# Eight experts over all tokens replaced by two experts per token, with rows routed through DRAM

**Trace summary.** How to read it: one execution, slowest core, us unless ns; L and a number is a source line. 1 busy time by engine, 2 the same in 40 slices (tenths; PEclk the granted TensorE clock), 3 DMA queues, 4 the chain that set the end, 5 groups by cost and what they waited for, 6 DMA issues and landing times.

```text
span 495.8 us, 10264 instructions
## 1 busy us (share of the span) xinstructions
PE 463.5 (93%) x3473; PEld 357.2 (72%) x3473; DVE 369.2 (74%) x701; ACT 393.1 (79%) x763; POOL 244.9 (49%) x369
## 2 busy tenths in 40 slices
PE   2589999999999999999999989998999999999993
PEld 1377777777777777777777766876788888888882
DVE  2586777777777778778777884769869868976886
ACT  4637887787878887878777889897989998998991
POOL 7645524554676867797663130535234423342323
PEclk9998999999999999999999999999999999999998
DMA  3454354433224333432432007311100720072010
GB/s 111 129 146 129 82 146 113 114 82 107 70 66 129 111 83 65 119 80 61 128 109 65 1 1 116 81 44 42 42 2 1 142 50 2 25 131 38 0 44 21
DMA packets 33803, 37.53 MB, mean 76 GB/s; under 512 B 4108, under 2 KB 26552, under 8 KB 33752
## 3 DMA queue, kind: packets, MB, share of 16 engines
q1 hardware_dynamic: 33720, 36.88, 29.5%
q0 software_dynamic: 32, 0.00, 0.0%
HBM read 27.36 MB, written 9.50 MB: 74 GB/s over the span
## 4 chain that ended last, share of the span: by engine, by line
PE 82%; DVE 5%; ACT 4%; issue 2%; DMA 2%; POOL 2%; SPq 1%; POOLq 0%; DVEq 0%; ACTq 0%
PE bank L342 16%; PE bank L354 15%; PE bank L471 14%; PE bank L493 12%; PE bank L434 11%; PE bank L413 3%; PE bank L453 2%; DVE negmax L899 2%; PE bank L522 1%; PE bank L509 1%; PE bank L420 1%; DMA x<-L_attn_x 1%; ACT probs L642 1%; PE bank L539 1%; ACT kstack L604 1%
## 5 line engine op out<-in xcount | busy, mean ns | idle before, releaser
L899 DVE TENSOR_REDUCE negmax<-bank 128x2 f32<-128x512 f32 x256 | 169.7, 685 | 64.9 <-PE bank L434 64.2
L642 ACT ACTIVATE probs<-bank 128x512 f32<-128x512 f32 x256 | 144.6, 597 | 28.5 <-PE bank L471 27.1
L471 PE MATMUL bank<-qstack,kstack 128*128 128x256 f32 x512 | 121.6, 321 | 1.2 <-DVE negmax L899 0.8
L434 PE MATMUL bank<-kstack,qstack 96*128 96x256 f32 x512 | 106.5, 293 | 3.6 <-DVE negmax L899 1.7
L471 PEld LDWEIGHTS bank<-qstack,kstack 128*128 128x128 f32 x512 | 78.4, 190 | 35.2 <-ACT probs L642 20.1
L354 PE MATMUL bank<-kstack,w2h 128*128 128x512 f32 x256 | 100.7, 396 | 2.3 <-DVE probs L810 2.3
L604 ACT ACTIVATE kstack<-bank,vecs 128x512 fp32r<-128x512 f32 x128 | 87.9, 687 | 0.0
L434 PEld LDWEIGHTS bank<-kstack,qstack 96*128 96x128 f32 x512 | 81.2, 196 | 7.5 <-issue 3.8
L999 POOL TENSOR_TENSOR probs<-probs 128x512 f32<-128x512 f32 x27 | 42.7, 1582 | 86.6 <-DVE probs L810 86.6
L798 DVE TENSOR_TENSOR kstack<-probs,kstack 128x512 fp32r<-128x512 f32 x64 | 59.8, 947 | 16.0 <-ACT kstack L604 15.3
L493 PE MATMUL bank<-probs,vones 128*18 128x256 f32 x1024 | 67.8, 382 | 1.0 <-ACT probs L642 1.0
(11 more groups left out here) (128 smaller groups left out, 691.0 us busy)
## 6 DMA issues: line engine op xcount, KB each, us to landing
qk_parts<-parts SPq DMA_DIRECT2D x16, 512.0 KB, 2.9
kstack<-gate_weights SPq DMA_DIRECT2D x32, 256.0 KB, 5.4
qstack<-qk_parts SPq DMA_DIRECT2D x48, 128.0 KB
kstack<-qk_parts SPq DMA_DIRECT2D x192, 32.0 KB
w_raw<-L_ffn_W SPq DMA_DIRECT2D x16, 256.0 KB, 3.5
out<-probs SPq DMA_DIRECT2D x8, 128.0 KB, 1.8
x<-L_attn_x SPq DMA_DIRECT2D x1, 896.0 KB, 5.4
x<-L_attn_x SPq DMA_DIRECT2D x1, 128.0 KB, 2.3
```

Of the source, the lines that this page charges most:

```text
L434: mm = nc.tensor.matmul(row_bank(mid, h)[:, i * SEQ:i * SEQ + SEQ], q[0:BIAS_ROW, h // GH, i * P:i * P + P], k[0:BIAS_ROW, h, :], start=Tr ...
L471: mm = nc.tensor.matmul(st_bank[n % 3][:, i * SEQ:i * SEQ + SEQ], kstack[main % 3][:, head, i * P:i * P + P], qstack[main % 3][:, head // ...
L642: nc.scalar.activation(probs[:, n % NP].rearrange("p i t -> p (i t)"), st_bank[n % 3][:], ACT.Exp, scale=SCALE).then_inc(exp_done, 1)
L899: nc.vector.tensor_reduce(negmax[mid % 2][:, h, :], row_bank(mid, h)[:].rearrange("p (i t) -> p i t", i=QT), AX.X, ALU.max, negate=True).t ...
```

**Timings so far.**

| | us |
|---|---|
| median of 3 runs | 496.43 |
| range of these runs | 496.39 to 497.02 |
| profiled execution, its own time | 497.94 |
| span of its profile | 495.8 |
| PE busy in the span | 463.5 |
| ACT, DVE, POOL busy | 393.1, 369.2, 244.9 |

**Task.**

```python
x = x + attn(layernorm(x))                        # 16 heads of 8; the block adds its own input too
n = layernorm(x)
x1 = layernorm(n + attn2(n)) * g1 + be1
gate_probs = softmax(x1 @ Wg + bg)                # 8 experts
topk_p, topk_i = top_k(gate_probs, 2)
comb = sum(one_hot(topk_i, 8) * (topk_p / topk_p.sum()))
h = gelu(einsum('bsd,edf->bsef', x1, W1) + b1)    # W1: 8 x 128 x 512
y = einsum('bsef,efd->bsed', h, W2) + b2          # W2: 8 x 512 x 128
x = x + layernorm(x1 + einsum('bse,bsed->bsd', comb, y)) * g2 + be2
```

**Patch.** Each token's row is written to DRAM twice, once for each of its two experts, at a row computed from the count of earlier tokens with that expert. POOL does this by indirect DMA, 128 rows at a time, 32 in all. Then 39 blocks of 128 rows are fetched by indirect DMA, each holding rows of one expert (32 full blocks plus at most 7 for the remainders). PE transposes the block, reads the expert's number into a register, and multiplies with the rows stationary and the expert's weights as the moving side; the biases come in by one more matmul for each direction. The result is scaled by the token's share and written to DRAM by indirect DMA at the token's place. At the end both rows of each token are read back and summed with x1 on PE. The attention pipeline keeps its order; the weights are loaded and split two chunks to a step instead of one, and the region for the slots in DRAM is filled with empty rows during attention.

```diff
+TOP = 2
+NBLK = TOP * TOKENS // P + EXPERTS - 1
...
+NG, NY, NX, NALT, AHEAD = 8, 4, 3, 7, 4
...
+        GATE_TILES = [slice(0, 12), slice(12, 14), slice(14, 16)]
...
-                def up(n, c):
-                    tb, e, k = n // EXPERTS, n % EXPERTS, FC * n + c
-                    if c == 0:
-                        pe.wait_ge(x1_split, tb + 1)
-                    if k >= NH:
-                        pe.wait_ge(gelu_done, k - NH + 1)
-                    elif k == 0:
-                        pe.wait_ge(exp_done, HEADS * TASKS)
-                        pe.wait_ge(combT_taken, EARLY)
-                    f = slice(c * P, c * P + P)
-                    for i, (w, v) in enumerate(((w1h, x1h), (w1l, x1h), (w1h, x1l))):
-                        mm = nc.tensor.matmul(h_bank[k % NH][:], w[:, e, f], v[tb % 2], start=(i == 0), stop=(i == 2))
-                    mm.then_inc(h_ready, 1)
-                def down(n, c):
-                    e, k = n % EXPERTS, FC * n + c
-                    if c == 0 and n >= 2:
-                        pe.wait_ge(y_taken, n - 1)
-                    if c == 0 and n == 1:
-                        pe.wait_ge(pv_taken, PASSES * TASKS)
-                    pe.wait_ge(h_split, k + 1)
-                    for i, (w, v) in enumerate(((w2h, hh), (w2l, hh), (w2h, hl))):
-                        mm = nc.tensor.matmul(y_bank[n % 2][:], w[:, e, c, :], v[k % NS], start=(c == 0 and i == 0),
-                                              stop=(c == FC - 1 and i == 2))
-                    if c == FC - 1:
-                        mm.then_inc(y_ready, 1)
...
+                def load_expert(k):
+                    if k < NBLK:
+                        if k == 0:
+                            pe.wait_ge(table_ready, 1)
+                        chosen[k] = pe.value_load(expert_of[0:1, k:k + 1], min_val=0, max_val=EXPERTS - 1)
+                def turn_x(k):
+                    if k >= NBLK:
+                        return
+                    pe.wait_ge(xg_in[k % NG], 16 * (k // NG + 1))
+                    if k >= 2:
+                        pe.wait_ge(xl_done, k - 1)
+                    nc.tensor.transpose(xt_bank[k % 2][:, 0:P], xg[k % NG][:, 0:D], ident[:]).then_inc(xtr_done, 1)
+                def up(k):
+                    if k >= NBLK:
+                        return
+                    e = chosen[k]
+                    if k == 0:
+                        pe.wait_ge(ones_set, 1)
+                        pe.wait_ge(b_in, 32)
+                    if k >= 2:
+                        pe.wait_ge(gelu_done, k - 1)
+                    nc.tensor.matmul(h_bank[k % 2][:], ones_rows, b1_rows[:, e, :], start=True, stop=False)
+                    pe.wait_ge(xh_done, k + 1)
+                    for w, v in ((w1h, xh), (w1l, xh)):
+                        nc.tensor.matmul(h_bank[k % 2][:], v[k % NX], w[:, e, :], start=False, stop=False)
+                    pe.wait_ge(xl_done, k + 1)
+                    nc.tensor.matmul(h_bank[k % 2][:], xl[k % NX], w1h[:, e, :], start=False, stop=True).then_inc(up_done, 1)
+                def turn_h(k):
+                    if not 0 <= k < NBLK:
+                        return
+                    pe.wait_ge(gelu_done, k + 1)
+                    if k == 1:
+                        pe.wait_ge(index_ready, 3)
+                        pe.wait_ge(table_ready, 1)
+                    if k >= 2:
+                        pe.wait_ge(hl_done, k - 1)
+                    for c in range(FC):
+                        mm = nc.tensor.transpose(ht_bank[k % 2][:, c * P:c * P + P], hs[k % NX][:, c * P:c * P + P], ident[:])
+                    mm.then_inc(htr_done, 1)
+                def down(k):
+                    if not 0 <= k < NBLK:
+                        return
+                    e = chosen[k]
+                    if k >= 2:
+                        pe.wait_ge(y_done, k - 1)
+                    to = y_bank[k % 2][:, 0:D]
+                    nc.tensor.matmul(to, ones_rows, b2_rows[:, e, :], start=True, stop=False)
+                    pe.wait_ge(hh_done, k + 1)
+                    for c in range(FC):
+                        for w in (w2h, w2l):
+                            nc.tensor.matmul(to, hh[k % NX][:, c * P:c * P + P], w[:, e, c, :], start=False, stop=False)
+                    pe.wait_ge(hl_done, k + 1)
+                    for c in range(FC):
+                        mm = nc.tensor.matmul(to, hl[k % NX][:, c * P:c * P + P], w2h[:, e, c, :], start=False, stop=(c == FC - 1))
+                    mm.then_inc(down_done, 1)
...
+                def add_up(q):
+                    if q == 0:
+                        pe.wait_ge(gelu_done, NBLK)
+                    if q >= 2:
+                        pe.wait_ge(unit_ready, q - 1)
+                    to = h_bank[q % 2][:].rearrange("p (i d) -> p i d", i=BT)
+                    tiles = slice(q * BT, q * BT + BT)
+                    nc.tensor.matmul(to, ident[:], rows[:, tiles, 0:D], start=True, stop=False)
+                    pe.wait_ge(y_back[q], 16)
+                    nc.tensor.matmul(to, ident[:], y_rows[:, tiles, 0, :], start=False, stop=False)
+                    nc.tensor.matmul(to, ident[:], y_rows[:, tiles, 1, :], start=False, stop=True).then_inc(sum_ready, 1)
...
+                count_spots(2)
+                load_expert(0)
+                turn_x(0)
+                turn_x(1)
+                for k in range(NBLK + 2):
+                    load_expert(k + 1)
+                    up(k)
+                    turn_x(k + 2)
+                    turn_h(k - 1)
+                    down(k - 2)
+                for q in range(QUARTERS):
+                    add_up(q)
...
+                sp.wait_ge(up_done, NBLK)
+                for i in range(NY):
+                    sp.wait_ge(y_sent[i], 16 * len(range(i, NBLK, NY)))
+                for q in range(QUARTERS):
+                    src = y_dram.rearrange("(p i k) d -> p i (k d)", p=P, k=TOP)[:, q * BT:q * BT + BT]
+                    sp.dma_start(y_rows[:, q * BT:q * BT + BT].rearrange("p i k d -> p i (k d)"), src).then_inc(y_back[q], 16)
+                for q in range(QUARTERS):
+                    sp.wait_ge(y_out_ready, q + 1)
+                    sp.dma_start(out_tiles[:, q * BT:q * BT + BT, :], xf[q]).then_inc(stored, 16)
+                sp.wait_ge(stored, 16 * QUARTERS)
...
+                def take_x(k):
+                    if k >= NBLK:
+                        return
+                    act.wait_ge(xtr_done, k + 1)
+                    if k >= NX:
+                        act.wait_ge(up_done, k - NX + 1)
+                    nc.scalar.activation(xh[k % NX], xt_bank[k % 2][:, 0:P], ACT.Copy).then_inc(xh_done, 1)
+                def gelu(k):
+                    if k >= NBLK:
+                        return
+                    act.wait_ge(up_done, k + 1)
+                    if k >= NX:
+                        act.wait_ge(htr_done, k - NX + 1)
+                    nc.scalar.activation(hs[k % NX], h_bank[k % 2][:], ACT.Gelu).then_inc(gelu_done, 1)
+                def take_h(k):
+                    if not 0 <= k < NBLK:
+                        return
+                    act.wait_ge(htr_done, k + 1)
+                    if k >= NX:
+                        act.wait_ge(down_done, k - NX + 1)
+                    nc.scalar.activation(hh[k % NX], ht_bank[k % 2][:], ACT.Copy).then_inc(hh_done, 1)
+                def take_y(k):
+                    if not 0 <= k < NBLK:
+                        return
+                    act.wait_ge(down_done, k + 1)
+                    if k >= NY:
+                        act.wait_ge(y_sent[k % NY], 16 * (k // NY))
+                    nc.scalar.activation(ys[k % NY], y_bank[k % 2][:, 0:D], ACT.Identity, scale=xg[k % NG][:, SHARE:SHARE + 1]).then_inc(y_done, 1)
+                def unit(q):
+                    act.wait_ge(rstd2_ready, q + 1)
+                    for i in range(BT):
+                        last = nc.scalar.activation(xf[q][:, i, :], h_bank[q % 2][:, i * D:i * D + D], ACT.Identity,
+                                                    scale=rstd2[:, 0, i:i + 1], bias=rstd2[:, 1, i:i + 1])
+                    last.then_inc(unit_ready, 1)
...
+                gate_exps(2)
+                take_x(0)
+                take_x(1)
+                for k in range(NBLK + 2):
+                    gelu(k)
+                    take_x(k + 2)
+                    take_h(k - 1)
+                    take_y(k - 2)
+                for q in range(QUARTERS):
+                    unit(q)
...
+                def gate_alt(part):
+                    tiles = GATE_TILES[part]
+                    dve.wait_ge(x1row_ready, tiles.stop // QT)
+                    for i in range(tiles.start, tiles.stop):
+                        if i >= NALT:
+                            dve.wait_ge(alt_sent[i % NALT], 16 * (i // NALT))
+                        nc.vector.tensor_copy(alt[i % NALT][:, SHARE:ROW], tags[:, 1, i, :])
```

(222 more changed lines are left out.)

372 lines of the change are left out of this document (155 added, 217 removed).

**Forecast.** PE was taken to bound the kernel in the expert stage. The terms 496 - 31 + 46 + 8 gave 519 us; the forecast was 517 us, 475 to 565 us in 8 of 10 cases, slower by over 0.2% at 0.71.

**Effect.** Slower: a run takes 4.7% more time than it did.

| | before | after |
|---|---|---|
| median, us | 496.43 (five runs, 496.14 to 500.23) | 520.44 (five runs, 519.99 to 525.15) |
| ratio, with its 95% interval | | 1.047 (1.0436 to 1.0505) |
| profiled execution's own time, us | | 525.15 |
| its span, us | 495.8 | 523.3 |
| PE busy, us | 463.5 | 432.8 |

The profiled execution is the longest of the five; the other four had spans of 518.2 to 518.7 us.

The account below looks back on a forecast made before the run.

Parts of the forecast that it names:

- PE would save in the expert stage: Expert stage on PE: arithmetic cut to a third but in smaller pieces; 39 blocks take 148 us, 31 us saved.
- A block was put at 3.8 us: Expert stage: PE's time for one block of 128 rows, including 0.2 us for reading the expert's number.
- the short float32r matmul: Expert blocks on PE: 13 matmuls of 128 columns, 0.18 us each from the nearest rows, 2.3 us a block.
- 0.12 us as the rival: Expert blocks on PE: short float32r matmuls at 0.12 us instead of 0.18 us, making a block 3.1 us.
- The stage before was put at 179 us: Expert stage before the change: 768 matmuls of 512 columns on PE, 179 us, ending near 480 us.
- The 0.2 us for reading the expert's number: Each expert block: reading the expert's number into a register in PE's own order adds 0.2 us.
- POOL and ACT would not bound the stage: Expert stage: ACT needs about 2 us and POOL two indirect DMAs a block, so neither bounds it.
- 24 of POOL's sends come ahead of the last task's norm and hold it back: Before the last task's norm: POOL issues 24 indirect sends at 1 to 1.2 us, 24 to 29 us from about 298 us.
- the first block starts near 346 us: Start of expert work: after sends and some 20 us of further steps, near 346 us instead of 300, 46 us lost.
- the end costs 22 us against 14 us before, 8 us lost: After the last block: DRAM round trip, three float32 matmuls per quarter, norms on four engines; 22 us against 14, 8 lost.
- The way to the other side: Short matmuls at 0.12 us or sends under 1 us: blocks of 3.0 us, kernel 480 us; faster by over 0.2%: 0.27.

**Why the prediction was right in its number and wrong in its terms.**

**The main cause.** The routed experts need 68.5 us less of PE (118.4 us instead of 186.9 us), but PE goes 59.7 us longer without expert work before them, and the kernel runs 31.0 us longer after them: 22 us lost. Another 5.4 us of the profile's difference lie in the attention part before. Before, expert work started 4.7 us after POOL began the norm of the second last attention task, beside the last task's tail. After, no block can be fetched until the last row's slot is known and every row has been sent, and that took 64.3 us. The largest part that a run isolates is POOL's issuing of the 32 sends, each an indirect DMA that writes 128 rows: with all of them left out (and so no result computed) the stretch took 37.8 us and the kernel 493.36 us, 0.7% under the kernel before; with half left out 45.1 us and 501.53 us, against 520.44 us. The 37.8 us that remain are the chain of the last task's norm, gate, counts and table up to the first fetch. The 31.0 us at the end weigh more than the 26.6 us of the sends; only 7 us of them were isolated, and no run took the rest away.

**That PE would save in the expert stage: right, and mis-sized.** A block was put at 3.8 us, 148 us for 39. It took 2.93 us, and the stage 118.4 us. The term that failed is the short float32r matmul, 13 to a block, taken from rows of other shapes at 0.18 us, with 0.12 us as the rival (3.8 us lies between the two sums of 4.1 and 3.3 us); it starts every 0.11 us. The stage before was put at 179 us and was 186.9 us. The 0.2 us for reading the expert's number did not show: PE had no idle time between blocks. That POOL and ACT would not bound the stage held: between 400 and 420 us they were busy 13.8 and 11.1 us of 20.

**That 24 of POOL's sends come ahead of the last task's norm and hold it back: right as a fact, wrong as the reason.** They ran from 310.4 to 340.6 us at 1.26 us each, a little over the 1 to 1.2 us assumed. But with the sends moved behind the last norm the kernel took 520.28 us, the same. What counts here is how many POOL issues before the first fetch, not in which order.

**That the first block starts near 346 us: too early by 19 us**, 5 us of which is the later attention part of that execution. Missed were POOL's four additions of 4.9 us and the stalled conversion of the indices ahead of the first send, at 310.4 and not at 298 us, and the last counts on PE, 7.0 us at the granted clock of 0.50, the lower level of 1.2 GHz (an estimate from the first counts at full clock gives 3.7 us).

**That the end costs 22 us against 14 us before, 8 us lost: it is 39.7 us against 8.7 us, 31.0 us lost.** Both sides were off: before, PE's last expert matmul ended at 487.15 us of 495.8 us. The trip of the results to DRAM and back takes 7.5 us; with the closing reads made early, from another tensor, the stretch from PE's last block to POOL's drain shrank from 29.0 to 22.0 us. The rest is four quarters of norms handed between PE, DVE, POOL and ACT, about 4 us each, and 6.8 us in which nothing is left but POOL's drain: 10.46 us long, against 1.21 us in the kernel before, which issues no indirect DMA.

So 30 us too much for the blocks stood against 19 us too little for the routing and 18 us too little for the end, and 517 us (the sum written out gave 519 us) came out close to 520.44 us. The direction came out right, but not by the balance that was given: the stretch before the first block was to cost more than PE saves by itself, 46 us against 31 us. Measured, it costs 59.7 us (65 us with the later attention part) against 68.5 us saved; only with the 31.0 us at the end is the kernel slower. That the number is so close is luck: the misses cancel. The way to the other side, short matmuls at 0.12 us and sends under 1 us, came true in its first half only: its blocks of 3.0 us are what was measured.

**What a send's record covers.** For a DMA that POOL generates, the Trainium skill ("Perfetto Trace Analysis", "DMA Instruction — SWDGE (GPSIMD)") says that the record ends when the last descriptor is written, and not when the data have moved. This trace agrees: the last send's record ends at 360.4 us, and POOL's next instruction, the first fetch, which waits for the data, starts at 362.6 us.

**What to carry to other kernels.**

Routing the rows did not pay here, as PE, the engine that was relieved, had little else to do while it went on: look for what can run beside the routing before counting the arithmetic saved. Count the end as well, where the last results have nothing to run beside them. Count indirect DMAs one by one on POOL's queue (here 1.26 us each from start to start), and count those that must be issued before the first consumer apart from those that run beside it. A sum that comes out right proves none of its terms: measure each stretch by itself.

**What the runs showed of the hardware that was not expected.**

- **POOL's drain grows with the indirect DMAs it has issued.** It took 10.46 us with 110 of them (32 sends, 39 fetches, 39 writes of results), 9.15 us with 94 and 7.84 us with 78: 0.082 us for each, with 6.8, 5.5 and 4.2 us of the drain behind the last store. In the kernels with 110 it was the same 10.46 us with the sends moved, with matmuls added on PE or with the reads made early. The row of the kernel with half of the sends, and of that with none (ns, least, median, most):

```profile
L278 POOLq DRAIN  x1: 9152/9152/9152, 490.3 to 490.3; - x1
```

```profile
L278 POOLq DRAIN  x1: 7842/7842/7842, 481.3 to 481.3; - x1
```

- **A short conversion on DVE lasted as long as POOL's work beside it.** The first of two conversions of 12 indices took 4.58 us and ended at 310.03 us, just after POOL's four additions (305.05 to 309.99 us); the second, of the same shape, took 0.16 us. The Trainium skill ("SBUF — State Buffer", "SBUF: two separate sides") calls the pair of ports that DVE and POOL share an exclusive lock: a DVE operation in a two-port mode and a POOL operation cannot both have it, and the one that comes second is blocked for the whole instruction. The trace agrees with a wait of that kind, but the conversion lasted over all four additions of 1.25 us, and not over one; it was not isolated.
- **The granted clock stayed at its lower level, 1.2 GHz, where PE counted as busy.** PE had been idle from 310 to 330 us. From 340 to 350 us it ran 44 matmuls of 8 to 128 columns and counted as 93% busy, and the granted clock was 0.50. In the kernel with added matmuls of 512 columns it was 1.00 from 310 to 330 us.
- **Short float32r matmuls of 128 columns start 0.11 us apart**, half of the 0.23 us of those with 512 columns.
